# Attention queries and keys: feature-major products and DMA spreading in place of packed transposes

### What does this kernel compute?

```python
def _attention(h, W_qkv, b_qkv, W_proj, b_proj):          # 16 heads of 9 features
    q, k, v = (h @ W_qkv + b_qkv).reshape(b, l, 3, H, D) ...
    scores = jnp.einsum('blhd,bmhd->bhlm', q * D ** (-0.5), k)
    attn = jax.nn.softmax(scores, axis=-1)
    return jnp.einsum('bhlm,bmhd->blhd', attn, v).reshape(b, l, c) @ W_proj + b_proj

# block: adaLN from silu(cond) @ W_ada + b_ada; x is 16 x 128 x 144
x = x + gate_msa * _attention(_modulate(_layernorm(x), shift_msa, scale_msa), ...)
x = x + gate_mlp * (gelu(_modulate(_layernorm(x), shift_mlp, scale_mlp) @ W_fc1 + b_fc1) @ W_fc2 + b_fc2)

# rotation: P is 144 x 64; v fills the skew matrices A (one 64 x 64 matrix per batch element)
U, _ = jnp.linalg.qr(P)
v = jax.nn.silu(cond) @ W.T + b
R = expm(A)
z = x @ U
out = x + (z @ R - z) @ U.T
```

### What was edited?

Queries and keys are computed feature-major: the weights are the stationary operand, regrouped once by VectorE into `wp1` and `wp2` (columns in the order head group, feature, head of the group, with a tenth feature that is one for keys and zero for queries). Per element this makes six products of 128 columns and two of 144 for the values, where there were two of 432. ScalarE copies the result to `flatQK` and `flatR`, and four DMA transfers spread it into `QK`, 32 rows per group of heads, of which 22 rows keep the zeros written at the start. The maxima go to a tile of their own, are transposed as 16 rows, copied by ScalarE and written into the tenth row of the queries by a fifth DMA transfer. The twelve packed transposes per element, the copies of their results, and the clearing of the maxima's column are gone. The softmax scale moves into the exponential. The 63 small DMA transfers that build the skew matrices, before issued in one run by SyncE, are spread over stages 0 to 3, a quarter of them on ScalarE, which also issues the transfer of the gates.

The diff, cut to its core:

```diff
+    DX = D + 1
+    P3, P1 = 3 * 4 * DX, 8 * DX
+    PW = 2 * P3 + P1
...
-        qstk = [sb(f"qstk{p}", [128, H, SL]) for p in range(2)]
-        kstk = sb("kstk", [128, H, SL])
-        QT, QM = sb("QT", [128, 4, 128]), sb("QM", [128, 4, 128])
-        KT = [sb(f"KT{p}", [128, 4, 128]) for p in range(3)]
+        QK = [sb(f"QK{p}", [128, 4, 2, 128]) for p in range(3)]
+        mx = [sb(f"mx{p}", [128, 4, 4]) for p in range(2)]
+        maxT = [sb(f"maxT{p}", [H, 128]) for p in range(2)]
+        flatQK, flatR = sb("flatQK", [P3, 2, 128]), sb("flatR", [P1, 128])
...
+        def entry_row(eng, i):
+
+            at = (RD - 1) * i - i * (i - 1) // 2 - i
+            eng.wait_ge(s_v, min(4, (at + RD - 2) // 504 + 1))
+            eng.dma_start(A0[i:i + RD + 1:RD, :, :], v[:, at:at + RD]).then_inc(s_win, 16)
...
             sp.wait_ge(s_gsb, 1)
             sp.dma_start(gates_dram, gates_sb[:, :]).then_inc(s_gst, 16)
-            sp.wait_ge(s_gst, 16)
-            gd = gates_dram.rearrange("(a b) n -> a (b n)", a=1)
...
+            def queries_and_keys(b):
+
+                sp.wait_ge(s_flat, 2 * b + 2)
+                wait(sp, s_ST, 2 * b - 4)
+                for r in range(3):
+                    sp.dma_start(QK[b % 3][32 * r:32 * r + DX, :, :, :],
+                                 flatQK[4 * DX * r:4 * DX * r + 4 * DX, :, :]).then_inc(s_keys[b % 3], 16)
+                sp.dma_start(QK[b % 3][96:96 + DX, :, :, :], flatR[:, :]).then_inc(s_keys[b % 3], 16)
+
+            def maxima(b):
+
+                sp.wait_ge(s_maxT, b + 1)
+                sp.dma_start(QK[b % 3][D:128:32, :, 0, :], maxT[b % 2][:, :]).then_inc(s_tops[b % 2], 16)
+
+            def entries(first, last):
+
+                for i in [i for i in range(RD - 1) if i % 4 < 3][first:last]:
+                    entry_row(sp, i)
+
+            queries_and_keys(0)
+            for b in range(B):
+                if b + 1 < B:
+                    queries_and_keys(b + 1)
+                if 1 <= b < 4:
+                    entries(13 * b - 3, 13 * b - 1)
+                maxima(b)
+                if b < 4:
+                    entries(13 * b - 1 if b else 0, 13 * b + 10)
...
+            for p in range(3):
+                nc.gpsimd.memset(QK[p][:, :, :, :], 0.0).then_inc(k_keys, 1)
...
-                for t, m, n in ((hT1[:, :], mod1, C1), (hT2[0:C2, :], mod2, C2)):
-                    nc.scalar.activation(t, bank[4][0:n, (0 if n == C1 else 128):(128 if n == C1 else 256)], ACT.Identity,
+                for t, m, n, at in ((hT1[:, :], mod1, C1, 256), (hT2[0:C2, :], mod2, C2, 384)):
+                    nc.scalar.activation(t, bank[4][0:n, at:at + 128], ACT.Identity,
                                          bias=m[:, 0, b:b + 1], scale=m[:, 1, b:b + 1]).then_inc(s_hT, 1)
...
-            def keys_copied(b):
-                act.wait_ge(s_kT, b + 1)
-                wait(act, s_ST, 2 * b - 4)
-                nc.scalar.activation(KT[b % 3][:, :, :].rearrange("p j t -> p (j t)"), bank[5], ACT.Copy).then_inc(s_KT, 1)
-
-            def queries_copied(b):
-                act.wait_ge(s_qT, b + 1)
-                wait(act, s_S, 2 * b)
-                nc.scalar.activation(QT[:, :, :].rearrange("p j t -> p (j t)"), bank[4], ACT.Copy).then_inc(s_QT, 1)
-
-            def queries_again(b):
-
-                act.wait_ge(s_qmT, b + 1)
-                wait(act, s_ST, 2 * b)
-                nc.scalar.activation(QM[:, :, :].rearrange("p j t -> p (j t)"), bank[5], ACT.Copy).then_inc(s_QM, 1)
-
-            def stacked(b):
+            def flattened(b):
+
                 act.wait_ge(s_qkv, b + 1)
-                wait(act, s_qmT, b - 1)
-                wait(act, s_kT, b)
-
-                def per_head(which):
-                    return bank[4][:, C * which:C * which + C].rearrange("p (h d) -> p h d", h=H)
-
-                nc.scalar.activation(qstk[b % 2][:, :, 0:D], per_head(0), ACT.Copy, scale=SCALE).then_inc(s_stk, 1)
-                nc.scalar.activation(kstk[:, :, 0:D], per_head(1), ACT.Copy).then_inc(s_stk, 1)
+                wait(act, s_keys[(b - 1) % 3], keys_in(b - 1) if b else 0)
+                nc.scalar.activation(flatQK[:, :, :], banks[0:P3, 4:6, 0:128], ACT.Copy).then_inc(s_flat, 1)
+                nc.scalar.activation(flatR[:, :], bank[4][0:P1, 128:256], ACT.Copy).then_inc(s_flat, 1)
+
+            def values_copied(b):
+
                 wait(act, s_pv, 2 * b - 4)
-                nc.scalar.activation(V[b % 3][:, :, VO:VO + D], per_head(2), ACT.Copy).then_inc(s_V, 1)
+                nc.scalar.activation(V[b % 3][:, :, VO:VO + D], bank[5][:, 128:128 + C].rearrange("p (h d) -> p h d", h=H),
+                                     ACT.Copy).then_inc(s_V, 1)
+
+            def maxima_copied(b):
+
+                act.wait_ge(s_maxTp, b + 1)
+                wait(act, s_tops[b % 2], tops_in(b - 2) if b > 1 else 0)
+                nc.scalar.activation(maxT[b % 2][:, :], bank[4][0:H, 0:128], ACT.Copy).then_inc(s_maxT, 1)
 
             def exponentials(b, g):
                 act.wait_ge(s_ST, 2 * b + g + 1)
                 wait(act, s_pv, 2 * b - 1 + g)
-                nc.scalar.activation(E[:, g, :, :, :].rearrange("p r j t -> p r (j t)"), scored(g), ACT.Exp).then_inc(s_E, 1)
+                nc.scalar.activation(E[:, g, :, :, :].rearrange("p r j t -> p r (j t)"), scored, ACT.Exp,
+                                     scale=SCALE).then_inc(s_E, 1)
 
             def attention(b):
-                if weighing(b):
-                    queries_again(b - 1)
+                if only(b, 0):
+                    act.wait_ge(s_gst, 16)
+                    gd = gates_dram.rearrange("(a b) n -> a (b n)", a=1)
+                    act.dma_start(gates[:, :, :].rearrange("p b n -> p (b n)"),
+                                  gd.to_broadcast([128, B * 2 * C])).then_inc(s_gld, 16)
                 if prepares(b):
                     modulated(b + 1)
                 if closing(b):
                     act.wait_ge(s_pv, 2 * b - 2)
                     wait(act, s_Ot, b - 2)
                     nc.scalar.activation(Osb[:, :], bank[6][:, 0:256], ACT.Copy).then_inc(s_O, 1)
-                if prepares(b):
-                    stacked(b + 1)
                 if weighing(b):
                     exponentials(b - 1, 0)
+                if prepares(b):
+                    flattened(b + 1)
+                    values_copied(b + 1)
                 if only(b, B + 1):
                     modulated_main(0)
                     modulated_main(1)
...
                     nc.scalar.activation(oT2[0:C2, :], bank[5][0:C2, 128:256], ACT.Copy).then_inc(s_oT, 1)
+                if scoring(b):
+                    maxima_copied(b)
                 if weighing(b):
                     exponentials(b - 1, 1)
+                if isinstance(b, int) and 1 <= b < 4:
+                    for i in range(20 * b - 17, min(20 * b + 3, RD - 1), 4):
+                        entry_row(act, i)
...
+                wait(dve, s_maxTp, b - 1)
+                nc.vector.tensor_reduce(mx[b % 2][:, :, 2 * g:2 * g + 2], scored.rearrange("p r (j m) -> p r j m", j=2),
                                         AX.X, ALU.max, negate=True).then_inc(s_max, 1)
...
+            def weights_by_group():
+
+                dve.wait_ge(s_ldq, 48)
+                dve.wait_ge(s_clear, 2)
+                for to, t in ((wp1, wqkv1), (wp2, wqkv2)):
+                    for which in range(2):
+                        heads = t[:, C * which:C * which + C].rearrange("p (j r d) -> p r d j", j=4, r=4)
+                        three = to[:, P3 * which:P3 * which + P3].rearrange("p (r d j) -> p r d j", r=3, d=DX)
+                        fourth = to[:, 2 * P3:PW].rearrange("p (d j w) -> p d j w", d=DX, j=4)[:, :, :, which]
+                        nc.vector.tensor_copy(three[:, :, 0:D, :], heads[:, 0:3, :, :]).then_inc(s_wp, 1)
+                        nc.vector.tensor_copy(fourth[:, 0:D, :], heads[:, 3, :, :]).then_inc(s_wp, 1)
+                own = ident[:, C2:K2]
+                nc.vector.tensor_copy(three[:, :, D, :], own.rearrange("p (r j) -> p r j", r=1).to_broadcast([128, 3, 4])).then_inc(s_wp, 1)
+                nc.vector.tensor_copy(fourth[:, D, :], own.to_broadcast([128, 4])).then_inc(s_wp, 1)
+
             moments(0)
             modulations(0, bank[6])
             gram_copied()
             normalized(0)
             modulations(1, bank[3])
+            weights_by_group()
...
+            def bank5_left(b):
+
+                pe.wait_ge(s_flat, 2 * min(b + 2, B))
+                pe.wait_ge(s_V, min(b + 2, B))
...
             def bank5_read(b):
 
-                wait(pe, s_KT, min(b + 2, B))
+                bank5_left(b)
...
-                pe.transpose(bank[4][:, 0:128], xn[:, 0:C1], ident[:, :])
-                pe.transpose(bank[4][0:C2, 128:256], xn[:, C1:C], ident[:, :]).then_inc(s_xnT, 1)
+                pe.transpose(bank[4][:, 256:384], xn[:, 0:C1], ident[:, :])
```

(139 more changed lines are left out.)

25 lines of the change are left out of this document (6 added, 19 removed).

### What did one profiled run look like?

One profiled execution on the slowest core, in us unless ns is written; L12 is line 12 of the kernel. 1 busy time (PEld: TensorE's weight loads), 2 busy tenths in 40 slices (PEclk: granted clock), 3 DMA queues, 4 the chain that ended last, 5 costly groups with the idle time before them and its releaser, 6 DMA issues.

```text
span 295.7 us, 9035 instructions
## 1 busy us (share of the span) xinstructions
PE 260.2 (88%) x3219; PEld 178.9 (60%) x3219; DVE 195.9 (66%) x772; ACT 130.1 (44%) x274; POOL 121.2 (41%) x363
## 2 busy tenths in 40 slices
PE   1799799998998998989969889898878699999994
PEld 1547444656666666657656566766645435675983
DVE  7225965897778987888766856676655575741642
ACT  2014344655664464656625446564253156242121
POOL 7511453654544453665523345252242587200000
PEclk9999999999999999999999999999797799999999
DMA  7935300000000000000000000000000000000014
GB/s 204 267 73 202 123 4 10 11 11 8 6 2 2 2 3 2 4 1 2 2 2 2 3 3 0 4 2 2 4 0 2 2 2 0 2 0 0 3 40 122
DMA packets 9605, 8.41 MB, mean 28 GB/s; under 512 B 1888, under 2 KB 9158, under 8 KB 9432
## 3 DMA queue, kind: packets, MB, share of 16 engines
q1 hardware_dynamic: 9204, 7.07, 8.4%
q10 hardware_dynamic: 356, 0.75, 0.9%
HBM read 6.37 MB, written 1.20 MB: 26 GB/s over the span
## 4 chain that ended last, share of the span: by engine, by line
PE 73%; DVE 11%; issue 8%; POOL 4%; ACT 2%; ACTq 1%; DVEq 0%; POOLq 0%
PE banks L1337 6%; PE banks L1380 6%; PE banks L1598 6%; PE banks L1368 5%; PE banks L1200 5%; PE banks L1396 4%; PE banks L1332 4%; PE banks L1582 4%; PE banks L1441 4%; PE banks L1333 3%; PE banks L1417 2%; PE banks L1406 2%; PE banks L1588 1%; PE banks L1600 1%; PE banks L1189 1%
## 5 line engine op out<-in xcount | busy, mean ns | idle before, releaser
L419 POOL TENSOR_TENSOR shift<-rec,mhalf 64x1 f32<-64x1 f32 x63 | 34.4, 545 | 94.8 <-DVE rec L911 94.6
L971 DVE TENSOR_REDUCE qstk<-banks 128x8 f32<-128x1024 f32 x32 | 39.1, 1221 | 4.5 <-PE banks L1368 4.3
L562 ACT ACTIVATE E<-banks 128x1024 f32<-128x1024 f32 x32 | 32.8, 1024 | 6.9 <-PE banks L1380 6.5
L905 DVE TENSOR_SCALAR turned<-banks,flip 128x1 f32<-128x1 f32 x64 | 13.6, 213 | 29.6 <-PE banks L1441 29.3
L1380 PEld LDWEIGHTS banks<-QM,KT 32*128 32x128 f32 x512 | 17.5, 187 | 14.9 <-issue 14.9
L1380 PE MATMUL banks<-QM,KT 32*128 32x128 f32 x512 | 23.6, 299 | 1.5 <-issue 1.5
L1368 PE MATMUL banks<-KT,QT 32*128 32x128 f32 x512 | 23.3, 295 | 1.3 <-DVE wskT L730 0.9
L1441 PE MATMUL banks<-Z,ident 64*64 64x65 f32 x256 | 21.0, 240 | 3.1 <-DVE Z L916 2.7
L1396 PE MATMUL banks<-E,V 128*32 128x128 f32 x512 | 21.4, 287 | 1.4 <-DVE tmp L922 0.7
L1368 PEld LDWEIGHTS banks<-KT,QT 32*128 32x128 f32 x512 | 17.3, 185 | 7.5 <-issue 7.5
L1441 PEld LDWEIGHTS banks<-Z,ident 64*64 64x64 f32 x256 | 12.9, 132 | 13.5 <-issue 8.1
(11 more groups left out here) (251 smaller groups left out, 561.6 us busy)
## 6 DMA issues: line engine op xcount, KB each, us to landing
gates<-gates_dram SPq DMA_DIRECT2D x1, 2304.0 KB, 8.6
x_all<-in_x_dram SPq DMA_DIRECT2D x4, 288.0 KB, 6.4
out_dram<-x_all SPq DMA_DIRECT2D x8, 144.0 KB, 2.0
wskew<-in_L_cond_W_dram SPq DMA_DIRECT2D x4, 283.5 KB
A<-v SPq DMA_DIRECT2D x63, 4.0 KB
wada<-in_L_cond_W_ada_dram ACTq DMA_DIRECT2D x1, 432.0 KB
wfc1a<-in_L_cond_W_fc_dram SPq DMA_DIRECT2D x1, 288.0 KB
wfc2a<-in_L_cond_W_fc_dram SPq DMA_DIRECT2D x1, 288.0 KB
```

Of the source, the lines that this page charges most:

```text
L419: link(nc.gpsimd.tensor_tensor(shift[upper64, :], rec[lower, :], mhalf[lower, 0:1], ALU.pow))
L562: nc.scalar.activation(E[:, g, :, :, :].rearrange("p r j t -> p r (j t)"), scored(g), ACT.Exp).then_inc(s_E, 1)
L971: nc.vector.tensor_reduce(qstk[b % 2][:, 8 * g:8 * g + 8, D:D + 1].rearrange("p (j r) a -> p r (j a)", r=4), scored(g).rearrange("p r (j m ...
```

### How fast was the old version?

| | before |
|---|---|
| time, median of 3 | 299.14 us (298.86 to 301.7) |
| profiled execution | 297.53 us, span 295.7 us |
| TensorE matmul busy | 260.2 us (88%) |
| VectorE busy | 195.9 us (66%) |
| ScalarE busy | 130.1 us (44%) |
| GpSimd busy | 121.2 us (41%) |
| mean granted TensorE clock | 0.981 of full speed |
| chain that ended last | PE 73%, DVE 11%, issue 8%, POOL 4%, ACT 2% |

### What did the forecast say?

TensorE was taken to bound the sixteen attention stages (18.46 of 20 us busy), VectorE close behind. 299 us less 16 saved plus 8 taken back gave 291 us, range 281 to 302; faster by over 1% with chance 0.64.

### Did it help?

Change in run time: +3.2%.

The kernel after takes 306.92 us (median of 4 runs, 304.67 to 308.58) against 299.0 us (297.17 to 301.7) before: 1.032 times the time before, 95% interval 1.026 to 1.037. It is slower; 291 us was forecast, with 302 us as the upper end.

What follows compares the result with a forecast made beforehand.

Steps and rivals of the forecast that it cites:

- The saving on TensorE: Sixteen attention stages: 1.46 us of transposes removed, less added product and maxima-transpose time, net 1.0 us per element, 16 us over sixteen.
- The removed part: TensorE, per element: eight transposes for 1.02 us and four for 0.44 us go, together 1.46 us.
- The new product: TensorE, per element: 1056 columns instead of 864, costed at the same rate, 1.76 us against 1.44, 0.32 us more.
- What is taken back: Fullest stages: VectorE's chain becomes the limit after some 0.5 us; 0.5 us per stage taken back, 8 us.
- The wait for the second reduction of the maxima: Attention stages: the maxima's transpose, now earlier in TensorE's order, may wait for VectorE's reduction; no separate size given.
- The keys' path: Each stage: ScalarE copy, four 0.45 us DMA issues, about 2.0 us to landing; some 3.8 us, about TensorE's remaining short-stage work.
- The strongest case for a slower kernel: Each stage waits for keys' DMA: at 6 us, sixteen lose over 1.4 us beyond the saving, 306 us; slower chance 0.19.
- The start of the kernel: Start: regrouping weights on VectorE, some 2 us, replaces two transposes of the first element, about even.

### Why was the prediction wrong?

**The main cause.** The kernel became slower because the DMA issues now stand in the way of the first five stages, in two places that hide each other, and because TensorE spends more time at its lower clock with them. SyncE takes 0.75 to 0.76 us for each of the four transfers that spread an element's queries and keys, so the first scores of the next stage wait; ScalarE takes 0.65 us for each of the small skew-matrix transfers that it was given, five in a row, so the next element's input is late; SyncE's own share of them delays the keys further. With three of the four key transfers left out the kernel took 303.8 us, with the skew-matrix transfers left out 303.4 us, with both left out 296.9 us, against 306.9 us for the whole change (timed earlier, in four runs) and 297.0 us for the kernel before beside each of these. The skew-matrix transfers left out of the kernel before brought nothing (298.9 us, ratio 1.000, interval 0.995 to 1.004): the fault is where they were put, not that they exist. At nearly the same clock the gain is smaller but plain: three runs with both left out, at 0.947 to 0.948, took 299.0 us, the fastest run of the whole change, at 0.944, 304.7 us.

**The clock's part.** The four runs after have 34 to 42 us at 1.2 GHz (mean granted clock 0.932 to 0.944), the runs before mostly 14 to 25 us (0.958 to 0.976). Ten runs of one kernel, the change without the skew-matrix transfers, went from 295.4 us at 0.976 to 304.7 us at 0.932: 0.34 us of time for each us at the lower clock. By that, an estimate, the 11 us less at the lower clock when both kinds of transfers are left out (38 to 27 us, means over the runs) are about 4 of the 10 us gained, and the waits themselves about 6. Against the kernel before, whose runs have 18 us at the lower clock in the mean, the 20 us more are about 7 of the 9.5 us between the means (306.8 and 297.3 us), so the clock is the larger part of what was lost, and the waits' 6 us are in good part paid back by what TensorE saves.

The transfers bear on the clock: the mean time at the lower level falls from 38 us to 33 and 32 us with either kind left out and to 27 us with both. How they do so is not shown. In stage 10, where 10.2 us at the lower clock begin in the trace after, TensorE idles as long as in the trace before, which has the full clock there (waits of 2.5 and 2.4 us), and with products that nothing reads put into those waits one trace had no such stretch (stages 10 to 12 took 36.7 us instead of 42.0), but others elsewhere, and the runs took 305.4 us. The prediction had no term for the clock; the profile before had a granted clock of 1.00 in every stretch of those stages, and it was taken for granted that it would stay. The Trainium skill ("TensorE: Matmul & The Clock Gate", section "HAM oscillation — how this bites in real kernels") tells of DMA waits that put TensorE back to half its clock, and charges half of the time so spent. By that rule the cost is 0.5 us for each us; the ten runs here show 0.34, and one stage that took 12.1 us at the full clock and 15.1 us with 6.6 us at the lower shows 0.45.

**The saving on TensorE: right in kind, too large.** Forecast was 1.46 us of transposes removed, 0.43 us added, 1.0 us per element net. The removed part was right. The new product was costed by its columns alone, 1.76 us against 1.44, which is 0.32 us more; it takes 2.17 us against 1.64, 0.53 us more. It runs as two groups of four short products, and the first of each takes 0.4 us instead of 0.22; the old one paid such a start once (0.92 and 0.72 us for its halves). That makes the saving about 0.8 us, and TensorE's busy time agrees: 53.0 us before and 49.2 us after in stages 5 to 9, all at the full clock. It does come through where nothing else is in the way: stage 13, at the full clock in both traces, took 12.46 us before and 11.75 us after.

**What is taken back: right in size.** It was said that VectorE's chain would limit the fuller stages and take back 0.5 us a stage. With both kinds of transfers left out and the full clock throughout, stages 5 to 9 gain 1.4 us in all (57.4 to 56.0) where TensorE's 0.8 us each would be 4.0, so 0.5 us a stage is lost again. The mechanism is borne out in part: with the transfers left out, TensorE's waits in these stages for the elimination's result rose from 0.8 to 1.9 us, and those ahead of the transpose of the attention output, which now end with work on the matrix exponentials by ScalarE (2.3 us) and VectorE (1.6 us), from 3.1 to 3.9 us. The wait for the second reduction of the maxima, which the prediction feared, came three times in the whole execution after, 1.3 us in all.

**The keys' path: the step that failed.** It was costed as 3.8 us from ScalarE's copy to landing, with issues of 0.45 us each, read off one large weight load, and held to fit into what TensorE has left to do. An issue of these transfers takes 0.75 us. In stage 4 the path ran from the end of the copy at 85.99 us to the score product at 91.49 us, 5.5 us: 0.6 us until SyncE was free of skew-matrix transfers, 3.2 us of issues, and 1.7 us from the end of the last issue to the product. TensorE waited 1.9 us for it. The strongest case for a slower kernel named this very wait, at 6 us and 306 us of time, and that the number came near is luck: it needed a loss of 1.4 us in each of sixteen stages, where the trace has 6.5 us in six waits, and its sum holds only if the 1.4 us is counted before the saving (299 - 16 + 22 = 305), not beyond it as it says. Leaving out three of the four transfers gave back 3 us in the median. The Trainium skill's page "DMA: Bandwidth & Descriptors" (section "Anatomy of one DMA — SWDGE (gpsimd) path") puts the fixed cost of a transfer at about 2.0 us, mostly completion, and the issuing sequencer's dispatch at some 50 ns. These figures are for transfers issued by GpSimd; those issued by SyncE and ScalarE here held their engine for 0.5 to 0.76 us each (medians), with the 1.7 us above behind them.

**What was left out.** The diff moved 15 skew-matrix transfers to ScalarE's queue and put the other 48 between the keys' transfers. The prediction spoke of neither. This is half of what the transfers cost: in stage 4, 3.1 us of issues on ScalarE in one go stood ahead of the operation that feeds TensorE's next product. Left at nothing was the clock, too, with about 7 us.

**The start of the kernel: right.** Regrouping the weights on VectorE was called even with the two transposes that it replaced. TensorE waited 2.1 us for it (`wp`, one time), and the first scores come 23.9 us after TensorE's first transpose, 24.5 us before.

Not settled: why the clock falls where it does in a given run, and why TensorE still has 27 us at the lower clock with both kinds of transfers left out, against 18 us before; how much of the 1.7 us lost after stage 14 has another cause than the clock (21.0 us at the lower level there, against 11.2 before); and why stages 0 to 4 gain nothing even then (55.6 us with 3.4 at the lower clock, against 53.5). No run kept the change and issued the skew-matrix transfers in one run on SyncE as before; that would test directly what was argued from leaving them out.

### What carries over to other kernels?

Cost a small DMA transfer by what it holds its issuing engine for, as well as by its landing, and multiply by the number in a row: four issues of 0.75 us are a 3 us stage of their own, and on an engine that also computes they stop that computation. When two waits of an in-order pipeline run at the same time, taking one away gains little and seems to acquit it; take both away before you rule either out. Look at the clock of several runs of the kernel before, not of one profile, and give it a term with a range: here it moved the time of one unchanged kernel by 9 us. And before one trace without a slow stretch is taken to show what removed it, look for another trace that lacks it with nothing changed.

### What did the runs show of the hardware?

- One kernel, unchanged, ran in 295.4 to 308.3 us over ten runs, with mean granted clocks between 0.927 and 0.976.
- A stage of identical work took 12.1 us at 2.4 GHz and 15.1 us with 6.6 us of it at 1.2 GHz.
- TensorE's granted clock fell to 1.2 GHz in a stage of 14.8 us with waits of 0.9 and 1.6 us. In the kernel before it stayed at 2.4 GHz through a stage of 14.4 us with waits of 1.4, 0.7 and 0.3 us in one trace, and fell at the end of that stage with the same waits in another.
- SyncE was held for 0.75 us by each transfer of 40 KB within the chip's on-chip memory and for 0.57 us by one of 8 KB; the skew-matrix transfers of 4 KB held SyncE for 0.50 us and ScalarE for 0.65 us (medians).
- Eight transposes per stage, added where TensorE was about to wait, cost 7 us (313.6 against 306.9) of the 14 us that they take, although the mean granted clock was higher with them (0.951 to 0.967 against 0.932 to 0.944).
